# Causal self-attention of a decoder rewritten: scores taken once in fp32, weights turned on TensorE, values stationary, rotary partners by DMA

### What does this kernel compute?

```python
def _L0_attn_ref(x, wq, bq, wk, bk, wv, bv, wo, bo):   # 16 heads of 64
    q = (x @ wq.T + bq).reshape(Bx, Sx, H, DK).transpose(0, 2, 1, 3)
    k = (x @ wk.T + bk).reshape(Bx, Sx, H, DK).transpose(0, 2, 1, 3)
    v = (x @ wv.T + bv).reshape(Bx, Sx, H, DV).transpose(0, 2, 1, 3)
    q, k = _rope(q, k)            # q * cos + rotate(q) * sin; rotate: (x0, x1) -> (-x1, x0)
    scores = jnp.einsum('bhqd,bhkd->bhqk', q, k)
    scores = jnp.where(causal[None, None], -jnp.inf, scores)
    attn = jax.nn.softmax(scores / math.sqrt(DK), axis=-1)
    out = jnp.einsum('bhqk,bhkd->bhqd', attn, v)
    out = out.transpose(0, 2, 1, 3).reshape(Bx, Sx, H * DV)
    return out @ wo.T + bo
x = _layernorm(x + _L0_attn_ref(x, ...), axis=-1)
```

### What does the change do?

The first pass gets a function of its own, `own_attention_pass`; the other passes are as they were. It walks single steps t instead of a list per quad: in step t PE does `scores(t+2)`, `piece(t+20)`, `turn_p(t)`, every second step `values`, `attend(t-1)`, and once in four steps `out`; every 16 steps `turn_x`.

- q and k stay fp32 (`qk`), and the scores are taken once, as fp32 products of 64 rows; `scoresT`, `maxT` and the splits of q and k are gone. The scale 0.125 is in q's tables.
- q and k are projected once. DVE multiplies the projection by sine (`crossed`) and by cosine (`straight`); SP issues two DMAs within SBUF that swap neighbouring rows of `crossed` into `swapped`, each of 64 rows of 2 KB; POOL adds (three buffers of each).
- ACT takes the exponentials head by head with the maximum as bias and the sum as a by-product; DVE inverts the sums, POOL divides (`pn`), PE turns the four divided weights in fp32, ACT copies them to SBUF (`pt`).
- In `attend` the values are stationary (128 rows, 64 columns), the turned weights stream (128 columns, fp32); heads alternate between the PSUM partitions 0 to 63 and 64 to 127, so the result stands as `out` wants it, and ACT copies it (`attT`).
- `out` is eight fp32 products instead of 24 of fp16. Only the weights of q, k and v are split now.

The diff, cut to its core:

```diff
@@ new function, ahead of mixture_pass @@
+def own_attention_pass(nc, tag, src, dst, w, k):
+
+    HC = H // 2
+    NU = B * UNITS
+    PIECES = 2 * HC
+    NF, NV = NQUAD * PIECES, NQUAD * 2 * QUAD
+    AHEAD = 20
+    NR = 3
...
+        straight, crossed, swapped = (many(a, NR, [P, QUAD * S]) for a in ("straight", "crossed", "swapped"))
+        qk = [many("q", 2, [P, HC, QUAD * S]), many("k", 2, [P, HC, QUAD * S])]
+        v = many("v", 2, [P, QUAD, H * 64])
+        negmax, total, recip = (many(a, 2, [P, HU]) for a in ("negmax", "total", "recip"))
+        p, pn, pt = many("p", 2, [P, HU, P]), many("pn", 2, [P, HU, P]), many("pt", 2, [P, HU * P])
...
+            for t in range(FIRST, LAST):
+                f = t + AHEAD
+                if 0 <= f < NF:
+                    i = f % NR
+                    sp.wait_ge(s_sin, f + 1)
+                    wait(sp, s_qk, f - NR + 1)
+                    sp.dma_start(swapped[i][0:P:2, :], crossed[i][1:P:2, :]).then_inc(s_swap[i], 16)
+                    sp.dma_start(swapped[i][1:P:2, :], crossed[i][0:P:2, :]).then_inc(s_swap[i], 16)
...
+            def scores(u):
+                n, b, g = u // 16, u // 4 % 4, u % 4
+                if u == 0:
+                    pe.wait_ge(s_c[2], 16 * 4)
+                if b == 0 and g % 2 == 0:
+                    pe.wait_ge(s_qk, PIECES * n + 4 * g + 8)
+                wait(pe, s_exp, u - 1)
+                out = scp[u % 2]
+                nc.tensor.matmul(out[:], identb[:], causal[:], start=True, stop=False, skip_group_check=True)
+                for j in range(HU):
+                    r, c = place(g, j)
+                    mm = nc.tensor.matmul(out[:, j * P:(j + 1) * P], qk[0][n % 2][r, c, b * S:(b + 1) * S],
+                                          qk[1][n % 2][r, c, b * S:(b + 1) * S], start=False, stop=True,
+                                          skip_group_check=True)
+                mm.then_inc(s_S, 1)
+
+            def turn_p(u):
+                pe.wait_ge(s_norm, u + 1)
+                wait(pe, s_PT, u - 1)
+                for j in range(HU):
+                    mm = nc.tensor.transpose(ptp[u % 2][:, j * P:(j + 1) * P], pn[u % 2][:, j, :], ident[:])
+                mm.then_inc(s_T, 1)
+
+            def piece(f):
+                n, c, a = f // PIECES, f % PIECES // 2, f % 2
+                if f % PIECES == 0:
+                    pe.wait_ge(s_xlo, n + 1)
+                if f < 2:
+                    pe.wait_ge(s_wl, f + 1)
+                wait(pe, s_rot, f - 1)
+                o = slice(c * P, (c + 1) * P)
+                three(prj[f % 2][:], wh[names[a]][:, o], wl[names[a]][:, o], xh[n % 2][:], xl[n % 2][:])\
+                    .then_inc(s_prj, 1)
+
+            def values(i, t):
+                n, b, half = i // 8, i // 2 % 4, i % 2
+                if i == 0:
+                    pe.wait_ge(s_wl, 3)
+                wait(pe, s_y, outs_before(t))
+                wait(pe, s_xlo, turns_to(t))
+                wait(pe, s_v, i)
+                c, o = slice(b * S, (b + 1) * S), slice(half * 512, half * 512 + 512)
+                three(msc[:], xh[n % 2][:, c], xl[n % 2][:, c], wh["v"][:, o], wl["v"][:, o]).then_inc(s_vp, 1)
+
+            def attend(u):
+                row, g = u // 4, u % 4
+                n, b = row // 4, row % 4
+                pe.wait_ge(s_PT, u + 1)
+                pe.wait_ge(s_v, 2 * row + g // 2 + 1)
+                wait(pe, s_att, u)
+                for j in range(HU):
+                    h = 4 * g + j
+                    o = avp[64 * (j % 2):64 * (j % 2) + 64, (j // 2) * P:(j // 2 + 1) * P]
+                    mm = nc.tensor.matmul(o, v[n % 2][:, b, 64 * h:64 * h + 64], pt[u % 2][:, j * P:(j + 1) * P],
+                                          start=True, stop=True, skip_group_check=True)
+                mm.then_inc(s_AV, 1)
+
+            def out(row, t):
+                pe.wait_ge(s_att, 4 * row + 4)
+                wait(pe, s_xlo, turns_to(t))
+                wait(pe, s_v, vs_to(t))
+                wait(pe, s_y, row)
+                for c in range(HC):
+                    mm = nc.tensor.matmul(msc[:, 0:D], attT[row % 2][:, c, :], wo[:, c, :], start=(c == 0),
...
+            for t in range(FIRST, LAST):
+                n, f, i, row = quad_at(t), t + AHEAD, v_at(t), row_at(t, 5)
+                if n is not None:
+                    turn_x(n, t)
+                if 0 <= t + 2 < NU:
+                    scores(t + 2)
+                if 0 <= f < NF:
+                    piece(f)
+                if 0 <= t < NU:
+                    turn_p(t)
+                if i is not None:
+                    values(i, t)
...
+                    pe.wait_ge(s_ob, QUAD)
+                if 0 <= t - 1 < NU:
+                    attend(t - 1)
+                if row is not None:
+                    out(row, t)
...
+            def turned(u):
+                act.wait_ge(s_T, u + 1)
+                wait(act, s_AV, u - 1)
+                nc.scalar.copy(pt[u % 2][:], ptp[u % 2][:]).then_inc(s_PT, 1)
+
+            def exps(u):
+                i = u % 2
+                act.wait_ge(s_max, u + 1)
+                wait(act, s_norm, u - 1)
+                for j in range(HU):
+                    ins = nc.scalar.activation(p[i][:, j, :], scp[i][:, j * P:(j + 1) * P], ACT.Exp, scale=1.0,
+                                               bias=negmax[i][:, j:j + 1], accum_out=total[i][:, j:j + 1])
...
+            for t in range(FIRST + 1, LAST):
+                n, i = quad_at(t), v_at(t)
+                if n is not None:
+                    high(n)
+                if 0 <= t < NU:
+                    turned(t)
+                if 0 <= t + 2 < NU:
+                    exps(t + 2)
+                if i is not None:
+                    values(i)
+                if 0 <= t - 1 < NU:
+                    attended(t - 1)
...
+            def norm(u):
+                i = u % 2
+                pool.wait_ge(s_rec, u + 1)
+                wait(pool, s_T, u - 1)
+                nc.gpsimd.tensor_tensor(pn[i][:], p[i][:], recip[i][:].unsqueeze(2).to_broadcast([P, HU, P]), ALU.mult)\
+                    .then_inc(s_norm, 1)
+
+            def add(f):
+                n, c, a, i = f // PIECES, f % PIECES // 2, f % 2, f % NR
+                pool.wait_ge(s_swap[i], 32 * (f // NR + 1))
+                pool.wait_ge(s_rot, f + 1)
+                wait(pool, s_S, 16 * (n - 2) + (14 if c < 4 else 16))
+                nc.gpsimd.tensor_tensor(qk[a][n % 2][:, c, :], straight[i][:], swapped[i][:], ALU.add).then_inc(s_qk, 1)
...
+            def reciprocal(u):
+                i = u % 2
+                dve.wait_ge(s_exp, u + 1)
+                wait(dve, s_norm, u - 1)
+                nc.vector.reciprocal(recip[i][:], total[i][:]).then_inc(s_rec, 1)
+
+            def peak(u):
+                i = u % 2
+                dve.wait_ge(s_S, u + 1)
+                wait(dve, s_exp, u - 1)
+                nc.vector.tensor_reduce(negmax[i][:], scp[i][:].rearrange("p (h t) -> p h t", h=HU), AX.X, ALU.max,
+                                        negate=True).then_inc(s_max, 1)
+
+            def rotate(f):
+                c, a, i = f % PIECES // 2, f % 2, f % NR
+                dve.wait_ge(s_prj, f + 1)
+                wait(dve, s_qk, f - NR + 1)
+                wait(dve, s_swap[i], 32 * (f // NR))
+                nc.vector.scalar_tensor_tensor(out=crossed[i][:], in0=prj[f % 2][:], scalar=bias[:, a, c:c + 1],
+                                               in1=tables[a][1][:], op0=ALU.add, op1=ALU.mult).then_inc(s_sin, 1)
+                nc.vector.scalar_tensor_tensor(out=straight[i][:], in0=prj[f % 2][:], scalar=bias[:, a, c:c + 1],
+                                               in1=tables[a][0][:], op0=ALU.add, op1=ALU.mult).then_inc(s_rot, 1)
...
+                if 0 <= t + 1 < NU:
+                    reciprocal(t + 1)
+                if 0 <= t + 2 < NU:
+                    peak(t + 2)
+                if 0 <= t + AHEAD < NF:
+                    rotate(t + AHEAD)
...
-    attention_pass(nc, "own", a["x"], x1, group("own_"), k | {"sel": k["sel_own"]}, scale=0.125)
+    own_attention_pass(nc, "own", a["x"], x1, group("own_"), k)
...
-    c["cos"] = np.ascontiguousarray(np.tile(np.cos(emb).T.astype(np.float32), (2, QUAD)))
-    c["sin"] = np.ascontiguousarray(np.tile((np.sin(emb) * sign).T.astype(np.float32), (2, QUAD)))
+    partner = np.arange(dh) ^ 1
+    for name, scale in (("q", np.float32(dh ** -0.5)), ("k", np.float32(1))):
+        c[f"cos{name}"] = np.ascontiguousarray(np.tile(np.cos(emb).T.astype(np.float32) * scale, (2, QUAD)))
+        c[f"sin{name}"] = np.ascontiguousarray(np.tile((np.sin(emb) * sign).T.astype(np.float32)[partner] * scale, (2, QUAD)))
...
-        r["qs"], r["ks"] = cols(swap_pairs(wq)), cols(swap_pairs(wk))
+    r["bias"] = np.ascontiguousarray(np.stack([rows(bq), rows(bk)], axis=1))
```

(8 more changed lines are left out.)

233 lines of the change are left out of this document (added).

### What does the profiler show before the change?

How to read it: one execution, slowest core, us unless ns; L and a number is a source line. 1 busy time by engine, 2 the same in 40 slices (tenths; PEclk the granted TensorE clock), 3 DMA queues, 4 the chain that set the end, 5 groups by cost and what they waited for, 6 DMA issues and landing times. The chain is left out here.

```text
span 2207.9 us, 44797 instructions
## 1 busy us (share of the span) xinstructions
PE 1499.2 (68%) x16948; PEld 1058.8 (48%) x16948; DVE 1416.3 (64%) x3287; ACT 877.3 (40%) x1764; POOL 930.9 (42%) x1096
## 2 busy tenths in 40 slices
PE   4799999999999568888853058830426777753280
PEld 1466666666666435555542047830314555543170
DVE  4688888888896458887865035434455766754354
ACT  2344444444444246666622023310215766741330
POOL 3656465474470312222244700047234665661506
PEclk9999999999999679998965579975757887875595
DMA  2000000000000101111043112222221111104422
GB/s 88 1 9 4 10 10 4 10 9 5 10 4 7 39 24 49 28 37 40 18 138 105 52 40 70 64 56 63 73 74 32 27 46 28 32 21 143 148 69 72
DMA packets 161303, 97.10 MB, mean 44 GB/s; under 512 B 53059, under 2 KB 147821, under 8 KB 160964
## 3 DMA queue, kind: packets, MB, share of 16 engines
q1 hardware_dynamic: 154948, 82.02, 13.2%
q0 software_dynamic: 6144, 12.22, 1.8%
HBM read 52.57 MB, written 33.55 MB: 39 GB/s over the span
## 5 line engine op out<-in xcount | busy, mean ns | idle before, releaser
L639 POOL TENSOR_TENSOR own_full<-own_rot 128x512 f32<-128x512 f32 x128 | 162.6, 1270 | 160.6 <-DVE own_rot L714 151.0
L1177 POOL DMA_INDIRECT mix_got<-results,mix_fetch x96 | 94.9, 988 | 280.6 <-DMA results<-mix_yo 253.3
L741 DVE TENSOR_REDUCE cross_negmax<-cross_scores 128x4 f32<-128x512 f32 x256 | 173.7, 679 | 34.5 <-PE cross_scores L449 34.1
L265 POOL TENSOR_TENSOR cross_pl<-cross_pf,cross_ph 128x512 f16<-128x512 f32 x128 | 147.6, 1155 | 89.7 <-ACT cross_pf L576 89.1
L575 ACT ACTIVATE cross_ph<-cross_scoresT 128x512 f16<-128x512 f32 x256 | 152.9, 597 | 65.5 <-PE cross_scoresT L491 56.9
L489 PE MATMUL cross_scoresT<-cross_qk,cross_kblock 128*128 128x128 f16 x1024 | 164.8, 240 | 0.0
L491 PE MATMUL cross_scoresT<-cross_maxT,cross_sel 128*128 128x128 bf16 x1024 | 164.7, 240 | 0.0
L631 POOL TENSOR_TENSOR own_qkl<-own_full,own_qkh 128x512 f16<-128x512 f32 x128 | 157.7, 1235 | 0.0
L576 ACT ACTIVATE cross_pf<-cross_scoresT 128x512 f32<-128x512 f32 x256 | 152.8, 597 | 0.0
L553 ACT CAST own_qkh<-own_full 128x512 f16<-128x512 f32 x128 | 79.1, 618 | 158.8 <-POOL own_full L639 156.9
L380 PE MATMUL cross_attended<-cross_vl,cross_ph 128*128 128x9 f16 x1024 | 104.8, 171 | 50.4 <-DVE cross_att L751 46.0
(11 more groups left out here) (332 smaller groups left out, 5812.3 us busy)
## 6 DMA issues: line engine op xcount, KB each, us to landing
mix_stage<-in_mix_w SPq DMA_DIRECT2D x48, 256.0 KB
cross_kblock<-cross_krows SPq DMA_DIRECT2D x64, 128.0 KB
slots<-mix_blank SPq DMA_DIRECT2D x14, 512.0 KB, 6.1
mix_xg<-slots SPq DMA_DIRECT2D x56, 128.0 KB
results<-mix_yo SPq DMA_DIRECT2D x56, 128.0 KB, 1.8
cross_xin<-after SPq DMA_DIRECT2D x16, 256.0 KB, 3.3
cross_cin<-in_ctx SPq DMA_DIRECT2D x16, 256.0 KB, 3.4
after<-cross_xout SPq DMA_DIRECT2D x64, 64.0 KB, 1.5
```

The source lines that it names most:

```text
L265: ops.tensor_tensor(pl[g][:], pf[g % 2][:], ph[g][:], ALU.subtract).then_inc(s_plow, 1)
L639: nc.gpsimd.tensor_tensor(full[g % 2][:], rot[g % 2][0][:], rot[g % 2][1][:], ALU.add)\
L741: nc.vector.tensor_reduce(negmax[bb % 2][:, HU * seat(g):HU * seat(g) + HU], scp[g % 2][:].rearrange("p (h t) -> p h t", h=HU), AX.X, ALU. ...
```

### What were the times without the change?

| | us |
|---|---|
| time, median of 3 runs | 2192.21 (2181.61 to 2193.36) |
| span of the profiled execution | 2207.9 |
| the own pass in it (start to the first instruction of cross0) | 757.5 |
| PE busy in the own pass | 678.26 |
| DVE / ACT / POOL busy in the own pass | 589.41 / 313.14 / 370.15 |
| granted TensorE clock, own pass / the rest | 0.98 / 0.75 of full |

### Faster or slower?

The edit saved 9.1% of the run time.

The changed kernel takes 1996.74 us in the median (1989.99 to 2002.27), the kernel before 2188.62 us on the same terms: a ratio of 0.909, 95% interval 0.9032 to 0.9148. The profiled execution spans 2000.5 us. The own pass now ends at 559.36 us, where it ended at 757.5; from there to the end of the program the two traces have 1441.1 and 1450.4 us. So the gain lies in the own pass, 198 us of the 207 between the two spans. The forecast was 2037 us; the time fell on the rival in which the heads overlap in `attend`, 1996 us.

A forecast was written before the change was run, and what follows sets the result against it. PE was taken to bound the own pass: opening 57, 108 steps of 4.33 us (468), 20 shorter steps 67, end about 9 and 1.5, 602.5 instead of 757.5; 155 us off 2192.21 gives 2037 us, range 1980 to 2110.

The forecast's parts named there:

- the rival in which the heads overlap in `attend`: PE's `attend`: records of heads in different array halves run side by side, 0.76 instead of 1.08 a step, 1996 us; chance 0.32.
- this price: Turning the weights on PE: 0.11 us each, 0.44 a step, kept against the skill's about 275 ns.
- the term of `attend`: PE's `attend`: eight fp32 records of 0.112 plus 0.095 and 0.093 for changes of shape, 1.08 us a step.
- The lower bound: PE's `attend`: records of two heads in different array halves overlap, 5 x 0.112 + 0.01 = 0.57 us.
- the scores' term: PE's scores without mask: eight records of 0.112 and 0.093 for the way back, within 1.30 us including mask 0.31.
- the 15.7 us between profile and median: Whole kernel: profiled execution 2053 us against median 2037 us, a gap left as it was.
- any price below 1.267: POOL's division of the weights: taken at 1.267 us; a lower price would gain nothing.
- Dearer records: PE's `attend`: every record pays for its weights, 1.66 instead of 1.08 a step, 74 us more, 2111 us; chance 0.12.
- turnings that wait for each other: PE's turning of weights: each finishes before the next, 4 x 0.16 dearer a step, 82 us, 2119 us; chance 0.03.
- the low clock: PE at 1.2 GHz: a step takes 4.33 us longer, slower than before from 36 steps on, at most 2590 us; chance 0.05.
- Waits that take PE's gain back: PE's steps: the 0.36 outside the pitches stay, at POOL's chain or a shared bank, 38 us, 2075 us; chance 0.10.

### Why was the prediction right in its path and its range and wrong in one term?

**What held.** PE sets the pace, at clock 1.00, and a step is the sum of PE's pitches: one product more on PE costs 0.216 a step, one division more on POOL nothing. The turning stands at 0.109 a record (302.45 to 302.98 are four of them and a change of shape of 0.095). The forecast was right to keep this price, but misread what stands against it. The Trainium skill (TensorE: Matmul & The Clock Gate, Part 4: PE-mode transpose) gives its about 275 ns as the duration of one bf16 transpose, not as the distance to the next; the records of these fp32 turnings last 272 ns, so on this the trace is close to it. Of the clock it says that the upper level doesn't engage for transposes; here 117 x 4 turnings ran in 460 us at granted clock 1.00, but among all the other products, so no run shows what turnings alone would do. Mask 0.32 (0.31 in the forecast), piece 0.66 (0.645), `out` 1.88 / 4 = 0.47 (0.45) are as taken. With scores 1.09, turning 0.53 with the change of shape, `attend` 0.58, half of the values 0.32 and the input's turning 0.03 they make 4.00, which leaves 0.05 of the 4.053 for waits (0.06 taken).

**The step that failed** is the term of `attend`: "I stay with 1.08, nearest to how PE's rows follow each other everywhere in this pass". It measures 0.58 and 0.095 at its start, 0.675. The lower bound, 0.57 without a loss at the borders, was the right end of the range, and the overlap's 0.76 the nearer price. Neither had the mechanism right: both let the second record of a head run beside the first of the next, five pitches, 0.56. In the trace the halves run side by side throughout, four pitches, 0.44, and 0.05 more behind the first pair and 0.09 at the change of shape make the 0.58. That 0.57 lies so near it is chance. The argument against it, "no row shows two records at once", was true and worth little: no row of before shows two shapes of half the array next to each other in different halves, so it couldn't have shown them. The Trainium skill (TensorEngine Tiling (Array Packing), Key Properties) states that different tiles multiply in parallel; with all heads in one half the same burst takes 1.02, in two halves 0.58, so the trace agrees with it, for halves of columns and, by 0.65 against 1.09, for halves of rows.

**A smaller miss the other way** is the scores' term, 0.99, which measures 1.09. The answer on L978 shows where: one record of the burst, the first, lasts 373 ns and the others 272, and the second starts 0.21 behind it instead of 0.11. The forecast paid for the change of shape before and after a burst, but not for its first record. The difference of a step, 4.33 - 4.053 = 0.28, is 0.40 from `attend` less 0.10 here and some hundredths in the others.

**The sum by stretches.** Rows of PE's timeline of the kernel after, the first of the pieces that follow the opening products, the scores of units 0 and 2, those of the first step without a piece (a step begins with the mask, 0.32 ahead of them), the last `attend`, and on POOL the next pass:

```profile
22.76 0.39 PE L952 MATMUL own_proj<-own_xl,own_wqh 128*128 128x512 f16 x1 [1.04 <-DVE own_obias L1231]
...
47.85 1.16 PE L978 MATMUL own_scores<-own_k,own_q 64*128 64x128 f32 x8
...
54.24 1.16 PE L978 MATMUL own_scores<-own_k,own_q 64*128 64x128 f32 x8
...
490.21 1.16 PE L978 MATMUL own_scores<-own_k,own_q 64*128 64x128 f32 x8 [0.25 <-issue]
...
549.83 0.78 PE L1020 MATMUL own_attended<-own_pt,own_v 128*64 128x128 f32 x8 [0.56 <-ACT own_attT L1098]
...
559.36 0.38 POOL L601 MEMSET cross_vh<- 128x64 f16 x1 [3.19 <-POOLq L43]
```

| | forecast | measured |
|---|---|---|
| opening, to the first middle step | 57 | 53.9 |
| 108 middle steps | 468 | 436.0 |
| 20 steps without a piece | 67 | 59.9 |
| last products, layer norm, start of the next pass | 10.5 | 9.5 |
| the own pass | 602.5 | 559.4 |

The 3 us of the opening are the third piece, which starts at 22.76 and not at 26; the 18 steps behind it take 31.2, as taken (31.4). 32 and 7 us are the steps. Of the other 9 us in the span, those behind the own pass, the sum says nothing: that code is the same, and the timed runs of one kernel differ by 12 us. The forecast carried the 15.7 us between profile and median along; in the kernel after they are 3.8. This is where luck helped the rival's 1996: its own pass, 602.5 - 41 = 561.5, is 2 us off, but its profile would span 2012 and spans 2000.5, and the 12 us by which profile and median came closer make that good.

**What the change puts on other engines.** The division takes 1.04 and not 1.267, as this row of the page shows, beside the swaps (KB each, median us from issue to landing):

```profile
L1124 POOL TENSOR_TENSOR own_pn<-own_p,own_recip 128x512 f32<-128x512 f32 x128 | 133.0, 1039 | 185.8 <-DVE own_recip L1173 185.8
...
own_swapped<-own_crossed SPq DMA_DIRECT2D x256, 128.0 KB, 2.0
```

It gains nothing, as the forecast said of any price below 1.267: POOL waits 185.8 us ahead of it. The swaps land in 2.0 us (1.8 taken), cost nothing in the middle steps and some 6 us in the opening, where the forecast named them as uncovered.

**The other rivals.** Dearer records (a burst of 1.66), turnings that wait for each other (0.27 apart) and the low clock are refuted by the rows above. Waits that take PE's gain back would show as PE's idle time. By the trace of the kernel after, (64.85 - 62.68) / 16 = 0.14 a step is idle where it was 0.22, but a part of that is mask products without a record. In the run with the heads in another order all 128 have one, and PE is busy for 99% of a stretch of the same steps:

```profile
60.00:500.00 440.00, 436.45 (x3238) 304.23 (x3236) 275.31 (x547) 276.61 (x1152) 276.61 (x279) 1.00 0.20 72
```

That leaves 3.55 us of 440 idle, some 0.03 a step, and a second division adds nothing to the step.

### What carries over to other kernels?

Where a product uses half of the array's rows or columns, give neighbouring products the other half: the burst of eight fp32 records costs 0.58 instead of 1.02 in columns and 0.65 instead of 1.09 in rows, there with a PSUM bank for each half. When a trace can't show whether two things overlap, that is no evidence that they don't; weigh the two ends of the bound alike, or look whether the traced program ever had the occasion. A bank that is taken from one stage for another's sake is missed in the stage with the least cover, here the opening.

### What did the runs show of the hardware that I had not expected?

- Two fp32 records in different halves of the array's columns run side by side at clock 1.00, and so do two in different halves of the rows that write different PSUM banks; they start 0.006 apart. The duration that the profile gives a record, 272 ns, is the same alone and beside another (a matmul's end is modelled there), so only the starts show it.
- The order of the heads in the program hardly matters within a burst of eight: 0.59 and 0.58, and a middle step of 4.060 against 4.053 us.
- The first fp32 record after a change of shape lasts 373 ns in the scores, or 323 in `attend` (there the first of each half), where the others have 272, and the next start comes 0.10 or 0.05 later, on top of the 0.095 at the change of shape.
- POOL multiplies 128x512 fp32 numbers by one number per head and query in 1.04 us and adds two tensors of that size in 1.27.
